# First choice of experts in four groups of eight tiles, and a third place for the parts of q and k in the projections

**Profile.** One profiled execution on the slowest core, in us unless ns is written; L12 is line 12 of the kernel. 1 busy time (PEld: TensorE's weight loads), 2 busy tenths in 40 slices (PEclk: granted clock), 3 DMA queues, 4 the chain that ended last, 5 costly groups with the idle time before them and its releaser, 6 DMA issues. The chain is left out here.

```text
span 2009.3 us, 42118 instructions
## 1 busy us (share of the span) xinstructions
PE 1664.4 (83%) x15604; PEld 800.9 (40%) x15604; DVE 1533.7 (76%) x2718; ACT 1175.9 (59%) x2162; POOL 845.1 (42%) x1064
## 2 busy tenths in 40 slices
PE   4799999997899999999999937699999998402991
PEld 2566666664233333333232324233333334401771
DVE  5768788886899999999999877688888896540224
ACT  2322222225498989898998844478777776301332
POOL 1100100004488887877887736121222221074454
PEclk8889999998899999999999978799999999555996
DMA  2187000003210100111012104111111121112445
GB/s 82 64 133 100 0 0 0 0 0 93 86 22 21 38 21 22 33 26 21 22 38 70 33 7 146 45 24 40 39 40 40 38 68 53 47 49 59 139 128 147
DMA packets 95449, 102.18 MB, mean 51 GB/s; under 512 B 28112, under 2 KB 62496, under 8 KB 94768
## 3 DMA queue, kind: packets, MB, share of 16 engines
q1 hardware_dynamic: 91184, 91.45, 19.1%
q0 software_dynamic: 4096, 8.43, 1.2%
HBM read 63.09 MB, written 36.47 MB: 50 GB/s over the span
## 5 line engine op out<-in xcount | busy, mean ns | idle before, releaser
L1336 DVE TENSOR_REDUCE ba_at_top<-ps 128x2 f32<-128x1024 f32 x512 | 588.5, 1215 | 20.5 <-PE ps L1200 18.8
L1451 ACT ACTIVATE ba_at_ring<-ps 128x512 f32<-128x512 f32 x1024 | 556.8, 597 | 70.0 <-PE ps L1226 56.6
L1497 POOL TENSOR_TENSOR ba_at_ring<-ba_at_ring,rb_near 128x256 f32<-128x256 f32 (+2 forms) x640 | 485.5, 788 | 150.1 <-ACT ba_at_ring L1451 144.2
L1336 DVE TENSOR_REDUCE ca_at_top<-ps 128x2 f32<-128x1024 f32 (+3 forms) x384 | 348.1, 953 | 66.9 <-PE ps L1200 33.5
L1451 ACT ACTIVATE ca_at_ring<-ps 128x512 f32<-128x512 f32 (+1 forms) x640 | 318.8, 553 | 105.0 <-PE ps L1226 102.9
L1226 PE MATMUL ps<-qop,kop 49*128 49x512 bf16 (+3 forms) x1792 | 320.5, 366 | 32.4 <-DMA qop<-ca_at_negm 7.9
L1200 PE MATMUL ps<-kop,qop 48*128 48x512 bf16 (+3 forms) x1792 | 312.4, 364 | 30.5 <-DVE ca_at_top L1336 11.6
L1245 PE MATMUL ps<-ba_at_ring,ba_at_low 128*32 128x256 f32 (+1 forms) x4864 | 328.8, 356 | 10.5 <-ACT ba_at_osb L1438 9.1
L1487 POOL TENSOR_SCALAR_AFFINE_SELECT ca_at_ring<-ca_at_ring 128x512 f32<-128x512 f32 x128 | 80.8, 644 | 357.1 <-ACT ca_at_ring L1451 357.1
L520 ACT ACTIVATE gm_sg<-ps,gm_bias 128x512 f32<-128x512 f32 x128 | 88.0, 687 | 235.1 <-PE ps L460 235.1
L1226 PEld LDWEIGHTS ps<-qop,kop 49*128 49x128 bf16 x1792 | 81.4, 93 | 346.6 <-ACT ba_at_ring L1451 186.0
(11 more groups left out here) (323 smaller groups left out, 1729.2 us busy)
## 6 DMA issues: line engine op xcount, KB each, us to landing
cs_fc<-in_fc_w SPq DMA_DIRECT2D x32, 256.0 KB
qk_parts<-ba_at_ring SPq DMA_DIRECT2D x24, 256.0 KB, 3.8
qop<-qk_parts SPq DMA_DIRECT2D x64, 96.0 KB
kop<-qk_parts SPq DMA_DIRECT2D x64, 96.0 KB
qk_parts<-ca_at_ring SPq DMA_DIRECT2D x24, 256.0 KB, 3.7
ex_xi<-expert_rows_in SPq DMA_DIRECT2D x16, 258.0 KB, 3.3
expert_rows_in<-gm_zero SPq DMA_DIRECT2D x1, 4096.0 KB
expert_rows_out<-gm_zero SPq DMA_DIRECT2D x1, 4096.0 KB
```

The lines of the kernel that those rows point to most:

```text
L1336: nc.vector.tensor_reduce(top[:, k0 // CH, half, :, pair, i % HB], k.ps[:, slot:slot + 2, 0:k1 - k0], AX.X, ALU.max).then_inc(a_read, 1)
L1451: nc.scalar.activation(ring[:, ring_of(u, n) * HG + t % HG, 0:width(n)], k.ps[:, B_BANK + bank_of(u, t), 0:width(n)], ACT.Exp).then_inc(ex ...
L1497: ins = nc.gpsimd.tensor_tensor(w, w, a.near[:, u % NG * HG + j, lo - (i - 1) * P:hi - (i - 1) * P], ALU.mult)
```

**Old kernel.**

| what | value |
|---|---|
| median of 3 runs | 2013.92 us (2013.01 to 2017.69) |
| profiled execution, its own time | 2011.04 us |
| its span, first to last instruction | 2009.3 us |
| mean granted TensorE clock | 0.921 |
| PE busy | 1664.4 us (83%) |
| DVE busy | 1533.7 us (76%) |
| ACT busy | 1175.9 us (59%) |
| POOL busy | 845.1 us (42%) |
| sends of the routing (L1840) | 64, 1019 ns mean |
| projections, loads and stores | 256 KB a store, 32 to 96 KB a load |

**Task.**

```python
h = _layernorm(x) * (1 + ca) + sa;  x = x + ga * L0_attn(h)   # state-space scan
h = _layernorm(x) * (1 + cb) + sb;  x = x + gb * L0_ffn(h)    # 16 experts, 4 of them per token
h = _layernorm(x) * (1 + ca) + sa;  x = x + ga * L1_attn(h)   # 16 heads of 8, bias by distance
h = _layernorm(x) * (1 + cb) + sb;  x = x + gb * L1_ffn(h)    # causal attention, then 16 experts, 2 per token
```

```python
logits = xt @ router_w;  probs = softmax(logits)
m1 = one_hot(argmax(probs));  m2 = one_hot(argmax(where(m1 > 0, -inf, logits)))
loc1 = cumsum(m1, 0) - 1;  loc2 = cumsum(m2, 0) - 1 + m1.sum(0)
m1 = m1 * (loc1 < C);  m2 = m2 * (loc2 < C)                   # C = 2 * ceil(T / E) = 512
xin = einsum('tec,td->ecd', dispatch, xt)                      # rows sorted by expert and slot
h = gelu(xin @ fc1 + b);  eout = (h @ fc2 + b) * 0.8;  out = combine @ eout
```

**Patch.** In the projections `parts` becomes a list of three places: two in the ring as before, the third in the upper half of `low`. Batch b uses place b % 3, every batch has a semaphore of its own, and ACT waits only ahead of chunk 6, for the stores of batch 0. POOL waits for the stores of batch 2 before it goes on to zero `low`.

In the routing the first choice runs in four groups of eight tiles. Logits go to two PSUM banks in turn. PE counts group 0 behind the logits of chunk 3 and group 1 behind those of chunk 6; ACT takes the exponential of group 0 after it has moved chunk 2, that of group 1 after chunk 6, the others at the end. `before` carries the counts of earlier groups. POOL sends eight tiles per group. The second choice runs over all 32 tiles behind the fourth group; both products for the gates come behind it.

```diff
@@ projection
-    parts = a.ring[:]...[:, 0:2 * 2 * 3 * L // 2].bitcast(BF16).rearrange("p (s o t n) -> p s o t n", s=2, o=2, t=3)
+    parts = [at.bitcast(BF16).rearrange("p (o t n) -> p o t n", o=2, t=3) for at in (
+        a.ring[:]...[:, 0:SIZE], a.ring[:]...[:, SIZE:2 * SIZE],
+        a.low[:, SLOTS * 2 * CH:SLOTS * 2 * CH + SIZE])]
...
-                    if i >= 2 * PER:
-                        act.wait_ge(stored[i // PER % 2], i // (2 * PER) * 6 * 16)
+                    if i >= 3 * PER:
+                        act.wait_ge(stored[i // PER - 3], 6 * 16)
...
             pool.wait_ge(rest2[o], NCH)
+        pool.wait_ge(stored[2], 6 * 16)
@@ route, PE
                     pe.wait_ge(moved, i + 1)
+                    if i >= 4 and i % 2 == 0:
+                        pe.wait_ge(ex_go, i // 2 - 1)
                     for t in range(4 * i, 4 * i + 4):
-                        ins = nc.tensor.matmul(k.ps[:, 2, t * E:(t + 1) * E], ...)
-                ins.then_inc(logits, 1)
+                        ins = nc.tensor.matmul(k.ps[:, LOGITS[i // 2 % 2], t * E:(t + 1) * E], ...)
+                    ins.then_inc(logits, 1)
+                    if i in (3, 6):
+                        count(0, i // 3 - 1)
+                count(0, 2)
+                count(0, 3)
+                count(1, 0)
@@ route, ACT
+                    if i in (3, 7):
+                        exps(i // 4)
+                exps(2)
+                exps(3)
@@ route, POOL
-                pool.wait_ge(to_ready, 1)
-                pool.wait_ge(dve_plain, NT // 2)
-                pool.wait_ge(act_plain, NT // 2)
-                send_copies(nc, k, r, 0)
-                pool.wait_ge(to_ready, 2)
+                for b in range(B):
+                    pool.wait_ge(to_ready, b + 1)
+                    pool.wait_ge(dve_plain, (b + 1) * TB // 2)
+                    pool.wait_ge(act_plain, (b + 1) * TB // 2)
+                    send_copies(nc, k, r, 0, range(b * TB, (b + 1) * TB))
+                pool.wait_ge(to_ready, B + 1)
                 pool.wait_ge(copied, B)
-                send_copies(nc, k, r, 1)
+                send_copies(nc, k, r, 1, range(NT))
@@ route, DVE
+                for b in range(B):
+                    ts = slice(b * TB, (b + 1) * TB)
+                    dve.wait_ge(logits, 2 * (b + 1))
+                    ...                        # largest, subtract, exponential by ACT, normalise
+                    first_of(part(ex, ts), 0, ts)
+                    places(0, ts, b + 1, totb[:], incb[:], keepb[:], b > 0)
+                    ...                        # before += counts of this group
+                dve.wait_ge(ex_go, B)
+                L_(vec.scalar_tensor_tensor(flat(l2), line(pick[:, 0, :, :]), NEG, flat(lg), ALU.mult, ALU.add))
+                first_of(l2[:], 1, every)
+                places(1, every, B + 1, tot[:], inc[:], keep1[:], True)
```

More of the change, by code:

```diff
@@ L1769, in _ @@
                 L_(vec.memset(keep1[:, :, 0:1], 0.0))
+                L_(vec.memset(keepb[:], 1.0))
+                L_(vec.memset(keepb[:, :, 0:1], 0.0))
                 dve.wait_ge(loaded, 48)
[L1771 to L1775, removed]
@@ new lines, in part, with wide, line, first_of @@
+                def part(t, ts):
+                    return t[:, ts, :]
+                def wide(t, ts):
+                    return t[:, ts].unsqueeze(2).broadcast_to([P, ts.stop - ts.start, E])
+                def line(t):
+                    return t.rearrange("p t e -> p (t e)")
+                def first_of(values, i, ts):
+                    top, one = col1[:, ts], part(c1, ts)
+                    order = k.cst[:, C_FIRST:C_FIRST + E].unsqueeze(1).broadcast_to([P, ts.stop - ts.start, E])
+                    L_(vec.tensor_reduce(top, values, AX.X, ALU.max))
+                    L_(vec.tensor_tensor(one, values, wide(col1, ts), ALU.is_equal))
+                    L_(vec.tensor_tensor(one, one, order, ALU.mult))
+                    L_(vec.tensor_reduce(top, one, AX.X, ALU.max))
+                    L_(vec.tensor_tensor(pick[:, i, ts, :], one, wide(col1, ts), ALU.is_equal))
+                    vec.tensor_copy(pickb[:, i, ts, :], pick[:, i, ts, :]).then_inc(ch_ready, 1)
@@ new lines, in _ @@
+                every = slice(0, NT)
+                for b in range(B):
+                    ts = slice(b * TB, (b + 1) * TB)
+                    dve.wait_ge(logits, 2 * (b + 1))
+                    raw = k.ps[:, LOGITS[b % 2], b * TB * E:(b + 1) * TB * E].rearrange("p (t e) -> p t e", e=E)
+                    L_(vec.tensor_reduce(col1[:, ts], raw, AX.X, ALU.max))
+                    vec.tensor_tensor(part(lg, ts), raw, wide(col1, ts), ALU.subtract).then_inc(ex_go, 1)
+                    dve.wait_ge(e_ready, b + 1)
+                    L_(vec.tensor_reduce(col1[:, ts], part(ex, ts), AX.X, ALU.add))
+                    L_(vec.reciprocal(col1[:, ts], col1[:, ts]))
+                    L_(vec.tensor_tensor(part(ex, ts), part(ex, ts), wide(col1, ts), ALU.mult))
+                    first_of(part(ex, ts), 0, ts)
+                    places(0, ts, b + 1, totb[:], incb[:], keepb[:], b > 0)
+                    ends = incb[:, :, TB - 1:TB].rearrange("p e a -> p a e")
+                    if b:
+                        L_(vec.tensor_tensor(before[:], before[:], ends, ALU.add))
+                    else:
+                        L_(vec.tensor_copy(before[:], ends))
@@ L1834, in _, with send_copies @@
                     vec.tensor_tensor(xs, xs, h, ALU.add).then_inc(r.x_plain, 1)
-def send_copies(nc, k, r, i):
-    for t in range(NT):
+def send_copies(nc, k, r, i, tiles):
+    for t in tiles:
         nc.gpsimd.indirect_dma_start(k.rows_in, bass.IndirectOffsetOnAxis(ap=r.to[:, i, t:t + 1], axis=0),
```

102 lines of the change are left out of this document (46 added, 56 removed).

**Effect.** Run time went down by 1.4%.

| kernel | median of 4 (range) | profiled execution: its time, span |
|---|---|---|
| before | 2014.99 us (2013.01 to 2017.69) | 2011.04, 2009.3 |
| after | 1985.36 us (1982.42 to 1990.78) | 1982.42, 1980.5 |

Ratio 0.9858, 95% interval 0.9841 to 0.9875: 29.6 us faster by medians, 28.8 by spans; 23.8 were forecast. Lines L1331 to L1454 of before are three higher after; the send stands on L1888.

A forecast was written before the change was run, and what follows sets the result against it. The prediction took POOL's 64 sends as the bound of the routing, SP's queue and store landings as limits in the projections. 19.0 + 2.6 + 2.2 = 23.8 us, median 2013.9 to 1990.1, range 1984.5 to 1996.

The forecast's parts named there:

- What bounds the kernel: Routing: the first experts' load waits for POOL's 64 back-to-back sends, which can end earlier only by starting earlier or sending faster.
- The sends start earlier, 22.0: Routing: row numbers of group 0 at 1731.2, first send at 1732.2, 22.0 us earlier, no POOL gap over 1 us.
- What the overlap costs, +3: Routing: sends beside more DVE work lose 3 us more, bounds 0 and 8, so the experts begin 19.0 us earlier.
- at the same rate: Routing: the earlier loss, 3.9 us over 28 us of DVE work, scaled to 54 us: 7.6, or 3.7 more.
- small steps hold nobody up: Routing: reason for the lower bound, 0 us of added send loss, referring to the first choice's small DVE steps.
- sends beside DVE take over 1.6 us: Routing: a sign that would show the forecast wrong, sends of over 1.6 us each beside DVE's work.
- The third place in `ba`, 2.6: Projections before `ba`: first operand loads and last stores come earlier, gaining 2.6 us; bounds 0.5 and 5.3.
- In `ca`, 2.2: Projections before `ca`: last twelve stores start about 1.9 us earlier, perhaps 0.3 from landing; gain 2.2, bounds 0 and 3.7.
- the lock adds DVE's time to the sends: Rival, routing: each DVE step shuts POOL out for its whole length, last send 28 us later, 2037 us; chance 0.03.
- the third place gives nothing: Rival, projections: DMA is full and SP issues no faster, so only the routing gains, 1994.9 us; chance 0.11.
- DVE is late: Rival, routing: groups cost DVE over about 10 us, second choice comes after 32 sends; with 12 us, 1997.8; chance 0.05.
- all comes through: Rival, whole kernel: sends lose nothing more (22.0), `ba` gains 5.3, `ca` 3.7, 31.0 in all, 1982.9 us; chance 0.10.

The follow-up runs named there:

- places_only: The change's projections (three places) with the routing of before: 2010.36 us, ratio 0.9986 to before.
- after_again: The changed kernel unaltered, executed again: 1982.58 to 1990.97 us in four runs; a fifth, 2216.47 at a lower granted clock, is left out.
- waits_moved: Changed kernel, but SP waits for all stores behind the second operand loads and first maxima, ACT behind the bias copies: 1980.66 us, ratio 0.9842 to before.
- beside_768: Changed kernel plus 30 DVE additions of two SBUF operands, 128x768, beside the last sends: 1992.61 us in a single execution, sends 93.3 us.
- route_only: The change's routing with the projections of before (two places, ACT waits ahead of chunks 4 and 6): 1991.44 us, ratio 0.9891 to before.

**Why the prediction was right, and where it was not.**

- *What bounds the kernel.* Right: the whole gain of the routing passed from the first send to the last send, to the experts' load, to the end, with 6.5 and 165 us behind it unchanged.
- *The sends start earlier, 22.0.* Measured 22.5, and within 0.4 of it in every kernel with this routing (19.2 to 19.5 against 41.7). The steps were sized right: 0.29 for 128 elements, the scan 0.42, PE's count behind chunk 3's logits. One table load for the exponentials (1.28, at 1715.69), and it cost nothing: the first exponential still waited 0.20 for DVE behind it. Groups took 8.3 to 8.6, forecast 8.8; POOL never waited.
- *What the overlap costs, +3.* **This term was mis-sized, by 3.8**: the sends took 0.8 less, not 3 more. The step was "at the same rate": it multiplied DVE's busy time by a mean loss (1164 against 958 ns). The loss is no rate, and it is not 0.2 us a send: of the sends in the earlier trace rows seven were held, by 0.18 to 1.00 us each, and the others, but for the first, lost nothing. A send is held only if it begins inside a step with two operands in SBUF (or that cast), and only to that step's end. The change put eight-tile steps of 0.17 to 0.42 us beside the first 20 sends, which cannot hold one for longer, and behind them the wide steps held seven sends, as before, by 2.6 us together instead of 3.6. The bound of 0 for "small steps hold nobody up" was the near end, but the measured term lies outside it: that it came out at -0.8 and not near 0 is where the sends happened to fall on the wide steps, and luck. Of the signs of being wrong, "sends beside DVE take over 1.6 us" was met by a single send (1.96); their means were 0.98 and 1.11.
- *The third place in `ba`, 2.6.* Measured 3.0 in the change, 2.2 in places_only, some 2.1 at equal clock. Chunk 6 came as early as forecast (15.6 behind the first part), and the next limit was the one named, the loads of the first operands. Two sizes were off. These loads began 1.7 earlier, about as forecast, but the twelve took 4.8 us from first to last instead of 4.35, so the score rows gained 2.1 and not 2.5. And the higher clock behind them, which the forecast had in its upper bound only, stands beside the other 0.9 of the 3.0; after_again, at the lower clock, gained 2.6.
- *In `ca`, 2.2.* Measured 1.2 in the change. The chain was right (last store's landing, second loads, maxima; waits_moved gains 4.1 by cutting it). The start of the last twelve stores was mis-sized: 1.35 earlier and not 1.9, because here too the twelve loads ahead of them took longer to issue (4.9 instead of 4.35), and they began 1.9 earlier. And the 0.3 that a quicker last landing was to give did not come (5.4, before 5.3). That landing differs by up to 1.9 us between executions with the same code there, and the granted clock moved chunk 6 by up to 1.3 more, so one execution of each kernel cannot size a gain of 1 to 2; like for like it is 1.0 to 2.0.
- *Rivals.* That the lock adds DVE's time to the sends (2037) fell, though beside_768 shows that 30 us of DVE steps of an unlucky length can cost 10.7. That the third place gives nothing (1994.9) fell in the stages: `ba` is shorter in every kernel that has it (at most 54.9) than in both that have not (at least 55.4). By whole times it is less sure: route_only lies 6 us above the changed kernel, places_only 3.3 below before, from 0 to 6. That DVE is late fell with the groups of 8.6 us. The measured 1985.36 lay between the forecast and "all comes through" (1982.9).
- Of 28.8 us, 1.3 lie in unchanged code and are scatter: eight executions of the changed kernel lie between 1982.4 and 1991.0, median 1985.9.

**What to carry to other kernels.**

Where one queue works off a list (here 64 sends of 1.26 us), split what feeds it so that the first item is ready early; the gain is the whole of the earlier start, as long as each later group is ready within the time of its predecessor's sends. Price the interference between two engines by phase and by the length of a single step, not by a mean loss times the overlap: short steps cost little, and of the four widths tried the one whose period (0.993 us) lay somewhat below that of the sends (1.265) cost most. Where a mean shows a loss, look at the single instructions before scaling it: here a few paid all of it. A gain of 1 or 2 us in front of a stage that scatters by as much is compared between executions with the same granted clock and the same landing of the DMA that decides, or over many executions.

**What was not expected of the hardware.**

- An indirect DMA's send on POOL that begins inside a DVE step with two f32 operands in SBUF ends 0.83 us behind the step's end (lengths of 1.68, 1.15, 1.59, 1.96 instead of 0.96), unless the step has less than 0.13 us left; one that begins in the 0.03 us between two steps takes 0.96, and the next step, 0.03 behind it, is not lengthened (1.23). So a run of equal steps forces the sends to a multiple of its own period: 1.985 = 2 x 0.993, 1.45 = 2 x 0.726, 1.305 = 4 x 0.326. Of the Trainium skill, "SBUF — State Buffer", section "SBUF: two separate sides", the trace agrees that the lock lasts to the end of a DVE step that came first, and that steps with two SBUF inputs take it (inside reductions, with one input, sends were not held; the cast of 128x512 elements to bf16, also one input, held one). It differs on the other direction: the page has the GpSimd side too hold the pair for its whole instruction, while here DVE steps begin 0.03 us into a send of 0.96 and are no longer for it.
- Identity activations that follow an exponential in the routing brought no second load of the exponential's table: one of 1.28 us (1715.69) for the four groups. The only other load of the stage, at its start (1707.12, L1745), is there before the change too.
